# Exponential ahead of the large part in the first layer, and another order of loads and constants at the start

### Which function is being tuned?

```python
def _L0_attn_ref(x, qkv_w, proj_w, proj_b, slopes):
    ...
    q = q * cos + _rotate_half(q) * sin
    k = k * cos + _rotate_half(k) * sin
    attn = jnp.einsum('bhqd,bhkd->bhqk', q, k) * SCALE
    attn = attn + alibi[None]      # min(j - i, 0) * slope * 8
    w = jax.nn.softmax(attn, axis=-1)
    out = jnp.einsum('bhqk,bhkd->bhqd', w, v)
    ...
x = x + _L0_attn_ref(_layernorm(x), ...)                       # x: 64 sequences x 64 x 128, 16 heads of 8
x = x + _L0_xattn_ref(_layernorm(x), ctx_1024, ctx_1024, ...)
x = x + _msa(_layernorm(x, ln1_w, ln1_b), w_qkv, w_proj)
x = x + _moe_mlp(_layernorm(x, ln2_w, ln2_b), gate_w, gate_b, w1, w2)   # one of 8 experts a token
```

### What was edited?

In the first layer ScalarE takes the exponential of V's second tile ahead of the large part of F; in the other layers the order stays. At the start, data of units 0 and 1 go first, then the constants of the first layer, its weights (straight into `wqkv_now`) and the slopes, then units 2 to 5, then the rest. The expert weights `w1` and `w2` are asked for at unit 6 and no longer at the start. The keys' bias is made on GpSimd between the reciprocal deviation and the bias addition of unit 0, the queries' bias on VectorE within unit 1, and the other constants after unit 3.

```diff
+EARLY = CONST["sin"][1]
...
-            sp.dma_start(consts[:, :], ins["consts"]).then_inc(c_in, 16)
             sp.dma_start(x[:, 0:4, :], xv[:, 0:4, :]).then_inc(x_in, 16)
+            sp.dma_start(consts[:, 0:EARLY], ins["consts"][:, 0:EARLY]).then_inc(c_in, 16)
+            sp.dma_start(wqkv_now[:, :, :].rearrange("p b c -> p (b c)"), ins["wqkv"][:, 0:3 * DIM]).then_inc(w0_in, 16)
+            sp.dma_start(slopes[:, :], ins["slopes"]).then_inc(w0_in, 16)
+            sp.dma_start(x[:, 4:12, :], xv[:, 4:12, :]).then_inc(x_mid_in, 16)
...
+            sp.dma_start(wqkv[:, 1:LAYERS, :, :].rearrange("p a b c -> p (a b c)"), ins["wqkv"][:, 3 * DIM:]).then_inc(w_in, 16)
+            sp.dma_start(consts[:, EARLY:], ins["consts"][:, EARLY:]).then_inc(w_in, 16)
+            sp.dma_start(x[:, 12:TILES, :], xv[:, 12:TILES, :]).then_inc(x_rest_in, 16)
...
                 if N is not None and N.layer < 2:
                     if N.least == 0:
+                        alibi_of_keys()
                         pool.wait_ge(w_in, 16 * WEIGHTS)
...
-                if F is None and G is not None:
-                    alibi_of_keys()
...
+                if N is not None and N.layer == 0 and isinstance(N.u, int) and N.u == 6:
+
+                    act.wait_ge(w_in, 16 * WEIGHTS)
+                    act.dma_start(w1[:, :], ins["w1"]).then_inc(moe_in, 16)
+                    act.dma_start(w2[:, :], ins["w2"]).then_inc(moe_in, 16)
-                if F is not None:
+                if F is not None and F.layer:
                     large_qk(F, par)
                 if V is not None:
                     exponentials(V, 1)
+                if F is not None and F.layer == 0:
+
+                    large_qk(F, par)
...
+            def scale_first():
+
+                dve.wait_ge(w0_in, 32)
+                nc.vector.tensor_scalar(wqkv_now[:, 0:2, :], wqkv_now[:, 0:2, :], QK_SCALE, None, ALU.mult).then_inc(w_now, 1)
...
+                    if N.least == 1:
+                        alibi_of_queries()
...
                 if G is None and N is not None:
+                    scale_first()
+                if N is not None and N.least == 3:
                     late_setup()
...
             pe.wait_ge(c_in, 16)
-            pe.wait_ge(w_in, 16 * WEIGHTS)
```

More of the change, by code:

```diff
@@ L206, in decoder @@
         c_in, w_in, moe_in = sem("c_in"), sem("w_in"), sem("moe_in")
-        x_in, x_rest_in = sem("x_in"), sem("x_rest_in")
+        x_in, x_mid_in, x_rest_in, w0_in = sem("x_in"), sem("x_mid_in"), sem("x_rest_in"), sem("w0_in")
         ctx_in = [sem("ctx_in0"), sem("ctx_in1")]
@@ L218, in decoder @@
         d_rope, d_qk, v_ready = sem("d_rope"), sem("d_qk"), sem("v_ready")
-        qk_scaled, d_lo, m1_free = sem("qk_scaled"), sem("d_lo"), sem("m1_free")
+        d_lo, m1_free = sem("d_lo"), sem("m1_free")
         w_now = sem("w_now")
@@ L295, in _ @@
         def _(sp):
-            sp.dma_start(consts[:, :], ins["consts"]).then_inc(c_in, 16)
             xv = ins["x"].rearrange("(t r) s d -> (r s) t d", r=2)
             sp.dma_start(x[:, 0:4, :], xv[:, 0:4, :]).then_inc(x_in, 16)
-            for dst, name in ((wqkv[:, :, :, :].rearrange("p a b c -> p (a b c)"), "wqkv"),
-                              (cols[:, :], "cols"),
-                              (rows[:, :, :].rearrange("p a c -> p (a c)"), "rows"), (slopes[:, :], "slopes"),
+            sp.dma_start(consts[:, 0:EARLY], ins["consts"][:, 0:EARLY]).then_inc(c_in, 16)
+            sp.dma_start(wqkv_now[:, :, :].rearrange("p b c -> p (b c)"), ins["wqkv"][:, 0:3 * DIM]).then_inc(w0_in, 16)
+            sp.dma_start(slopes[:, :], ins["slopes"]).then_inc(w0_in, 16)
+            sp.dma_start(x[:, 4:12, :], xv[:, 4:12, :]).then_inc(x_mid_in, 16)
+            for dst, name in ((cols[:, :], "cols"),
+                              (rows[:, :, :].rearrange("p a c -> p (a c)"), "rows"),
                               (wo[:, :, :].rearrange("p a c -> p (a c)"), "wo"), (bv[:, :], "bv"),
@@ L304, in _ @@
                 sp.dma_start(dst, ins[name]).then_inc(w_in, 16)
-            sp.dma_start(x[:, 4:TILES, :], xv[:, 4:TILES, :]).then_inc(x_rest_in, 16)
+            sp.dma_start(wqkv[:, 1:LAYERS, :, :].rearrange("p a b c -> p (a b c)"), ins["wqkv"][:, 3 * DIM:]).then_inc(w_in, 16)
+            sp.dma_start(consts[:, EARLY:], ins["consts"][:, EARLY:]).then_inc(w_in, 16)
+            sp.dma_start(x[:, 12:TILES, :], xv[:, 12:TILES, :]).then_inc(x_rest_in, 16)
             cv = ins["ctx"].rearrange("p (u c) -> u p c", c=COLS)
@@ L366, in alibi_of_keys @@
             def alibi_of_keys():
+                pool.wait_ge(w0_in, 32)
                 exact = probT[:, 1, :].rearrange("p (h s) -> p h s", h=HEADS)
@@ L516, in step @@
                     nc.scalar.activation(hT[:, :], m2[:, 0:COLS], ACT.Copy).then_inc(a_hT, 1)
-            act.wait_ge(c_in, 16)
             act.wait_ge(setup, 1)
-            act.wait_ge(w_in, 16 * WEIGHTS)
-            act.dma_start(w1[:, :], ins["w1"]).then_inc(moe_in, 16)
-            act.dma_start(w2[:, :], ins["w2"]).then_inc(moe_in, 16)
             def gate_zT(g):
@@ L576, in _, with alibi_of_queries @@
             nc.vector.tensor_scalar(pick16[:, :], const("pick"), QK_SCALE ** 2, None, ALU.mult).then_inc(setup, 1)
[L577 to L583, removed]
+            def scale_first():
+                dve.wait_ge(w0_in, 32)
+                nc.vector.tensor_scalar(wqkv_now[:, 0:2, :], wqkv_now[:, 0:2, :], QK_SCALE, None, ALU.mult).then_inc(w_now, 1)
+            def alibi_of_queries():
                 exact = probT[:, 0, :].rearrange("p (h s) -> p h s", h=HEADS)
@@ L592, in late_setup @@
                 dve.wait_ge(alibi_step, 4)
+            def late_setup():
+                dve.wait_ge(w_in, 16 * WEIGHTS)
+                nc.vector.tensor_scalar(wqkv[:, 1:LAYERS, 0:2, :], wqkv[:, 1:LAYERS, 0:2, :], QK_SCALE, None, ALU.mult)
+                nc.vector.tensor_scalar(cols[:, 0:2], cols[:, 0:2], QK_SCALE, None, ALU.mult)
                 nc.vector.tensor_scalar(ln2_scaled[:, :], cols[:, 4:6], X_SCALE, None, ALU.mult).then_inc(scaled, 1)
@@ L637, in step @@
                     if N.layer == 0:
-                        dve.wait_ge(x_in if N.least < 2 else x_rest_in, 16)
+                        dve.wait_ge(x_in if N.least < 2 else x_mid_in if N.least < 6 else x_rest_in, 16)
                     else:
@@ L988, in step @@
                     pe.wait_ge(a_hT, o + 1)
+                    if O.least == 0:
+                        pe.wait_ge(w_in, 16 * WEIGHTS)
                     if O.least:
```

### What does the profiler show before the change?

One profiled execution on the slowest core, in us unless ns is written; L12 is line 12 of the kernel. 1 busy time (PEld: TensorE's weight loads), 2 busy tenths in 40 slices (PEclk: granted clock), 3 DMA queues, 4 the chain that ended last, 5 costly groups with the idle time before them and its releaser, 6 DMA issues.

```text
span 594.3 us, 33984 instructions
## 1 busy us (share of the span) xinstructions
PE 463.6 (78%) x14356; PEld 377.4 (63%) x14356; DVE 447.5 (75%) x1211; ACT 278.1 (47%) x498; POOL 187.7 (32%) x274
## 2 busy tenths in 40 slices
PE   1289888989887999999999999976664205999950
PEld 1256666767665778888888888865563204777740
DVE  5767868888876689999988888853576653998963
ACT  1134444444542555665577667743441104777730
POOL 1621212121221122222212211100258781667650
PEclk9999999999999899999999999995765556999995
DMA  9912222221323244434333333320000101222219
GB/s 272 347 51 88 74 80 73 76 88 58 107 81 98 74 123 135 131 117 119 114 118 105 98 113 121 106 76 3 2 24 31 54 31 37 69 68 71 70 45 282
DMA packets 86873, 56.91 MB, mean 96 GB/s; under 512 B 6704, under 2 KB 84272, under 8 KB 86560
## 3 DMA queue, kind: packets, MB, share of 16 engines
q1 hardware_dynamic: 84256, 47.24, 27.1%
q0 software_dynamic: 2272, 4.67, 2.3%
q10 hardware_dynamic: 288, 4.19, 1.7%
HBM read 14.64 MB, written 16.28 MB: 52 GB/s over the span
## 4 chain that ended last, share of the span: by engine, by line
PE 50%; DVE 15%; issue 10%; POOL 9%; DMA 8%; ACT 4%; SPq 3%; DVEq 0%; POOLq 0%; ACTq 0%
PE psum L898 9%; PE psum L947 8%; PE psum L961 7%; POOL slots L416 7%; PE psum L1019 6%; PE psum L905 3%; DMA apart<-split 3%; PE psum L983 3%; PE psum L992 2%; PE psum L1026 2%; PE psum L1012 2%; DVE mrow L605 2%; ACT probT L451 2%; DMA xs<-slots 2%; PE psum L1139 2%
## 5 line engine op out<-in xcount | busy, mean ns | idle before, releaser
L451 ACT ACTIVATE probT<-psum 128x1024 f32<-128x1024 f32 x96 | 98.2, 1023 | 93.5 <-PE psum L947 93.0
L605 DVE TENSOR_REDUCE mrow<-psum 128x16 bf16<-128x1024 f32 x96 | 117.2, 1221 | 31.9 <-PE psum L898 31.2
L898 PEld LDWEIGHTS psum<-apart 32*64 32x64 f16 x6144 | 52.7, 107 | 45.4 <-issue 29.7
L898 PE MATMUL psum<-apart 32*64 32x64 f16 x6144 | 74.0, 199 | 8.9 <-issue 4.0
L947 PE MATMUL psum<-own,mrow 64*64 64x64 bf16 x3072 | 70.2, 196 | 9.3 <-issue 9.3
L382 POOL TENSOR_TENSOR veps<-mom,eps 128x2 f32<-128x2 f32 x48 | 15.4, 321 | 192.6 <-DVE mom L649 192.5
L947 PEld LDWEIGHTS psum<-own,mrow 64*64 64x64 bf16 x3072 | 58.4, 109 | 14.3 <-issue 10.2
L961 PE MATMUL psum<-probT,vb 128*18 128x64 f32 x3072 | 63.6, 224 | 1.2 <-issue 0.7
L1019 PE MATMUL psum<-seen,wqkv_now 128*128 128x256 f32 x192 | 53.6, 404 | 8.0 <-ACT seen L500 8.0
L395 POOL TENSOR_TENSOR x<-x,rows 128x256 f32<-128x256 f32 (+1 forms) x32 | 23.5, 734 | 95.0 <-DVE xn L691 92.4
L961 PEld LDWEIGHTS psum<-probT,vb 128*18 128x18 f32 x3072 | 46.5, 99 | 5.7 <-issue 1.1
(11 more groups left out here) (135 smaller groups left out, 1032.1 us busy)
## 6 DMA issues: line engine op xcount, KB each, us to landing
apart<-split SPq DMA_DIRECT2D x192, 128.0 KB
slots<-zero SPq DMA_DIRECT2D x48, 193.5 KB
w<-in_w ACTq DMA_DIRECT2D x2, 2048.0 KB, 13.7
xs<-slots SPq DMA_DIRECT2D x39, 64.5 KB
seen<-in_ctx SPq DMA_DIRECT2D x16, 128.0 KB, 2.4
y<-results SPq DMA_DIRECT2D x4, 512.0 KB, 6.2
out_x<-y SPq DMA_DIRECT2D x4, 512.0 KB, 4.9
results<-ys,result_row POOLq DMA_INDIRECT x39
```

The source lines that it names most:

```text
L451: nc.scalar.activation(probT[:, t, :], kq_ps, ACT.Exp, scale=SCALE / QK_SCALE ** 2).then_inc(a_exp, 1)
L605: nc.vector.tensor_reduce(mrow[:, t, :], qk_ps.rearrange("p (h s) -> p h s", h=HEADS), AX.X, ALU.max).then_inc(d_max, 1)
L898: last = mm(ps[64 * b:64 * b + 64, at:at + SEQ], apart[of, par, s, which, tok(t, b)], apart[of, par, s, 1 - which, tok(t, b)], start=first ...
```

### What were the times without the change?

| what | value |
|---|---|
| time, median of 3 | 595.42 us |
| profiled execution | 596.53 us, span 594.3 us |
| TensorE (PE) busy | 463.6 us (78%) |
| VectorE (DVE) busy | 447.5 us (75%) |
| ScalarE (ACT) busy | 278.1 us (47%) |
| GpSimd (POOL) busy | 187.7 us (32%) |
| first score matmul starts | 29.75 us |
| start of the second score matmuls of three steps | 103.32, 112.60, 122.10 us |
| one unit's four transfers: issue starts, lasts | 111.57, 2.88 us |
| first score matmul of the step after | 116.93 us |
| TensorE busy from 90 to 120 us | 28.19 of 30 us |
| DMA share from 10 to 30 us, from 90 to 120 us | 0.97, 0.24 |

### What was expected?

The head, up to the first scores, and some fourteen first-layer steps were taken to decide. The terms -4.5 + 1 + 2, part of the last doubtful, gave about -2.5 us: 593.0 us, between 588.5 and 597.5.

### Did it help?

Change in run time: +0.72%.

| | before | after |
|---|---|---|
| time, median of 10 runs each | 596.9 us | 601.86 us |
| ratio of the times | | 1.0072, 95% interval 1.0046 to 1.0098 |
| profiled execution, its span | 596.53, 594.3 us | 603.41, 601.2 us |
| first score matmul starts | 29.75 us | 24.82 us |
| rotary of the first layer's last unit starts | 163.40 us | 169.87 us |

The kernel became slower by 0.7%. The last two lines of the table place the loss: all of it lies in the first layer, though that layer's first scores begin 4.9 us earlier.

What follows compares the result with a forecast made beforehand.

Steps and rivals of the forecast that it cites:

- the head: Start up to the first scores: first scores expected near 25 us instead of 29.75, a gain of 4 to 5 us.
- the exponential's order: First-layer steps: scores wait for data instead of the exponential, 9.6 us against 9.4, about 12 steps, 2 us lost.
- The second term: Unit 6 of the first layer: expert weights fetched beside the split data's transfers give back about 1 us.
- The way named for the other side: First-layer steps: data landing 4.9 us after the small part makes steps 10 us or more, 7 us lost, about 599 us.

### Why was the prediction wrong?

The forecast was 593.0 us, a gain of about 2.5 us, and the kernel took 601.86 us against 596.9 before. Its sum had three terms: 4.5 us gained in the head, about 1 us lost by the expert weights at their new place, 2 us lost by the exponential's order. As written they give a gain of 1.5 us; one more was allowed for doubt about the last. The second term failed.

**Main cause: the load of the expert weights now runs into the small transfers.** In each step of the first layer four small transfers (`apart<-split`, half a megabyte in packets of 512 bytes) bring the split queries and keys of one unit to the scores of the next step. The change asks for 4 MB of expert weights in the middle of that layer, at unit 6, while four such transfers are being issued. The scores that need them started after 12.08 us of idle TensorE; with the load taken out altogether the idle time was 1.29 us and the kernel took 589.66 us instead of 601.86. In the kernel before, where the load was asked for at 9.95 us and nearly through by 24, before the first of these transfers were issued at 24.98, taking it out saved only 2.1 us (596.87 to 594.8). So the load costs 12.2 - 2.1 = 10.1 us more than it did, and the rest of the change gains 5.1 (594.8 to 589.66). That the two make the measured loss of 5.0 us (601.86 - 596.9 = 4.96) follows from the way they are formed. By the ratios to the kernel before, measured along with each, they are 8.2 and 3.9 us, each uncertain by about 3.

**The step that failed.** The prediction put "about 1 us" on the load at its new place, and named no row for it; in its sum this term measures about 10 us (8.2 by the ratios). The row was there: while the load ran in the kernel before, from 20 to 24 us, the other queue moved 106 packets with 0.05 MB, against 105 packets with 1.62 MB of the load. At that rate 4 MB take about 10 us, and in 10 us the other queue moves about a quarter of a unit's half megabyte. In the kernel after, 0.13 MB of the unit's split data were left when the load began, and they came through only as it ended, near 64.1 us. The Trainium skill's page "DMA: Bandwidth & Descriptors", section "Queues, rings and completion order", states that each DMA engine goes round the queues it has work for and switches at packet boundaries. The trace agrees for large packets from 58 to 62 us, with 118 packets of the load and 117 of the other queue, but from 54 to 56 us it has 48 and none. With the load cut into packets of 1 KB the wait fell from 12.08 to 6.05 us, so the packets' size is shown for about half of the wait; the other half is not explained by a run. The time of that kernel, 598.55 us, is 1.0065 of the kernel before (1.0044 to 1.0086), against 1.0072 (1.0046 to 1.0098) after the whole change, so no gain in time is shown for it.

**The place alone isn't the whole of it.** With the load put back to the start and all else of the change kept, the kernel took 597.14 us, so the load still costs 7.5 us there (597.14 - 589.66): the quicker head now had its first transfers in flight while the load ran, and the first scores waited 7.16 us. The new place itself thus accounts for 4.7 us (3.3 by the ratios), and the lost cover at the start for the rest. With the load moved to unit 6 and nothing else changed, the kernel took 598.67 us, 3.9 us above the 594.8 without a load (5.3 by the ratios). There the load was asked for 4.26 us after the transfers' issue began, against 2.83 us after the whole change; the transfers were nearly through, and the scores waited 0.56 us. That loss has another form: two idle stretches of TensorE, of 2.73 and 3.62 us, that lasted 0.22 and 1.29 us in the kernel before.

**The head: right in size.** A gain of 4 to 5 us was forecast from loading the first data, constants and one layer's weights ahead of the rest. The first scores start at 24.82 us instead of 29.75. GpSimd's reciprocal deviation of unit 1 ended at 15.81 us, within the 15 to 16 forecast, and held the rotary of the first unit as said. One detail missed: the transposes start at 9.72 us, not near 8, as the first normalisation took 3.09 us beside GpSimd instead of 0.60; the wait for GpSimd hid that.

**The exponential's order: the wait moved as forecast, the size was off.** The forecast was that the scores would wait for the split data instead of the exponential, and that a step would take 9.6 us against 9.4, 2 us lost in all. The wait did move. But the 4.3 us taken from the end of the split's small part to the next scores (116.93 - 112.52 = 4.41 by the rows) was only an upper bound, since TensorE had not been idle for data there. In the later units it is 117.56 - 113.84 = 3.72 us, and the step takes 8.85 us; up to unit 9 the transfers land later and most steps take about 10, for a reason that no run shows. The exponential's order alone left the time as it was (594.46 us, ratio 0.9996, 0.9966 to 1.0027), so the 2 us of loss did not come.

The way named for the other side, data landing late in every step, gave 599 us. That this number came close is luck: steps of about 10 us came up to unit 9 only and were made up for by the shorter ones behind, and the loss is one step that waited 12 us.

### What carries over to other kernels?

A large load that is put off to a "free" place shares the DMA engines with whatever small transfers each step waits for; before moving it, look in the trace at what the other queue moved beside it, in packets and in bytes. Here the large load was cheap (2.1 us) only because no step waited for small transfers while it ran, and a quicker head took that away as well (7.5 us with the load at its old place). When a change has several parts, price the one that the profile shows no row for with the widest bounds, not with the smallest number.

### What did the runs show that had not been expected?

Beside a load with packets of 16 KB, the other queue moved only 0.06 MB in 4 us, and cutting the packets to 1 KB halved the wait for the small transfers (12.08 to 6.05 us) but did not end it.

After the long wait TensorE ran slower for a while. Stretches of the kernel after (us, busy time of PE, PEld, DVE, ACT and POOL, granted clock, DMA share, GB/s):

```profile
44.00:51.00 7.00, 6.47 (x271) 4.49 (x272) 4.88 (x15) 2.59 (x5) 1.68 (x3) 1.00 0.23 67
51.00:64.70 13.70, 1.66 (x10) 1.36 (x10) 3.98 (x12) 1.79 (x3) 1.57 (x3) 0.75 0.84 327
64.70:69.00 4.30, 4.26 (x133) 2.54 (x134) 0.45 (x1) 0.00 (x0) 0.00 (x0) 0.59 0.01 4
```

The granted clock fell from 1.00 (2.4 GHz) ahead of the wait to a mean of 0.59 in the 4.3 us behind it, mostly the level of 1.2 GHz. The same pair of score matmuls took 1.03 us there and 0.59 us at the full clock. From these scores to the transposes behind them (L1005) it took 4.2 us (64.74 to 68.94), against 2.8 us at the full clock (108.71 to 111.47), so by estimate the wait cost 1.4 us more than its own length.

With the load alone moved to unit 6, TensorE stood idle 2.73 and 3.62 us in the middle of a row of like matmuls, both times beginning while the load ran; stretches of that kind are there without the load as well, but shorter (0.72 to 1.29 us in the kernel before, from 65 to 77 us). The trace names no engine and no transfer for them, but it shows a packet of 16 KB on the queue that the profile calls instruction (q8) inside both, from 59 to 60 us and from 66 to 67 us:

```profile
q8 instruction: 1, 0.02, 5.8%
...
q8 instruction: 1, 0.02, 5.8%
```

TensorE went on 1.5 and 1.4 us after these packets ended. The three stretches in the kernel before likewise end 1.2 to 1.6 us after such a packet. So TensorE probably waited for its own instructions, which came later beside the load; no run has tried it.
